# Second cross-attention: P as the stationary operand of P times V, and GpSimd sharing the int8 rounding

### What is the reference?

```python
# x: (4, 256, 512), ctx_4096: (4, 1601, 512)
x = x + _L0_xattn_ref(_layernorm(x), ctx_4096, ...)
x = x + _L0_ffn_ref(_layernorm(x), ...)
x = x + _L1_xattn_ref(_layernorm(x), ctx_4096, ...)       # the change acts here
x = x + _L1_ffn_ref(_layernorm(x), rmsnorm_weight, Wg, Wu, Wd)

# _L1_xattn_ref: H, KV, HD = 16, 4, 96, so G = 4 query heads share one key/value head
hidden = concat([context, latents])                       # 1857 keys
q, k, v = latents @ Wq.T, hidden @ Wk.T, hidden @ Wv.T
scores = einsum('bkgqd,bksd->bkgqs', q, k) / sqrt(96)
out = einsum('bkgqs,bksd->bkgqd', softmax(scores), v)
return out.reshape(...) @ Wo.T

# _L1_ffn_ref quantizes its weights on the fly, Wg and Wu (1376, 512), Wd (512, 1376):
ws = max(max(abs(W), axis=1) / 127, 1e-8)
Wq = clip(round(W / ws), -127, 127)
```

### Which lines change?

P times V has its operands exchanged. For each of the four heads the 128x128 block of P is stationary and V moves: the high part of P meets high and low V in one matmul of 194 columns, and the low part of P meets high V in one of 97. All four heads of the high part go first, then the low part. The output has queries on partitions and lies in two banks for all groups, two heads to a bank, with the sums for high and low V side by side; TensorE's turning of O falls away, ScalarE's copy grows from 97x512 to 128x776, and VectorE gets one more addition of 128x384 per group. As there is one set of banks, P times V of a group waits until ScalarE has copied that of the group before. The turn of the normalized output moves to step 13 and takes a bank in the ring of the maxima.

In `Int8Weights`, VectorE rounds the first tile of a weight group, and GpSimd the second tile (ten groups have one) one step later, after its own subtraction.

```diff
-            for n in range(G["n"]):
-                part = self.raw_of(g)[:, n * G["width"]:(n + 1) * G["width"]]
-                ins = dve.tensor_scalar(part, part, self.winv[0:G["rows"], G["first"] + n:G["first"] + n + 1],
-                                        self.ROUND, ALU.mult, ALU.add)
-            ins.then_inc(self.s_wq, 1)
+            self.rounded(dve, g, 0).then_inc(self.s_wq, 1)
+
+    def rounded(self, eng, g, n):
+        G = self.groups[g]
+        part = self.raw_of(g)[:, n * G["width"]:(n + 1) * G["width"]]
+        return eng.tensor_scalar(part, part, self.winv[0:G["rows"], G["first"] + n:G["first"] + n + 1], self.ROUND,
+                                 ALU.mult, ALU.add)
...
+    def on_pool(self, pool, e):
+        if e - self.ROUNDED - 1 in self.begins:
+            g = self.begins.index(e - self.ROUNDED - 1)
+            if self.groups[g]["n"] == 2:
+                pool.wait_ge(self.s_step, 3 * (g + 1))
+                self.rounded(pool, g, 1).then_inc(self.s_wq1, 1)
...
                 pe.wait_ge(self.s_wq, g + 1)
+                wait(pe, self.s_wq1, self.in_pairs(g))
...
             if t == TO + 1 and g:
-                here.append(("O", g - 1, 0, OT + (g - 1) % 2, None))
-            if t == TO + 3 and g:
-                here.append(("A", g - 1, 0, OT + (g - 1) % 2, None))
+                here.append(("O", g - 1, 0, None, None))
             if t == TS + 2 and g + 1 < G:
                 here.append(turn_of("S", g + 1, 0))
+            if t == TS + 3 and g:
+                here.append(turn_of("A", g - 1, 0))
...
-        oT = [psum[0:VW, OT + i, :] for i in range(2)]
+        o_ps = psum[:, OT:OT + R // PER, 0:PER * 2 * VW]
...
             def take_output(g):
                 act.wait_ge(s_pv, (g + 1) * T)
-                wait(act, s_tr, g)
-                act.activation(o_sb[:, :], oT[g % 2], ACT.Copy).then_inc(s_otc, 1)
+                wait(act, s_norm, g)
+                act.activation(o_sb[:, :, :], o_ps, ACT.Copy).then_inc(s_otc, 1)
...
                     elif kind == "O":
-                        dve.wait_ge(s_tr, g + 1)
-                        o = psum[:, bank, 0:R * VW].rearrange("p (r n) -> p r n", r=R)
-                        after(dve.reciprocal(rec[:, :], o[:, :, HD]))
+                        dve.wait_ge(s_otc, g + 1)
+                        o = o_sb[:, :, :].rearrange("p b (r s n) -> p (b r) s n", r=PER, s=2)
+                        after(dve.reciprocal(rec[:, :], o[:, :, 0, HD]))
+                        after(dve.tensor_tensor(o[:, :, 1, 0:HD], o[:, :, 0, 0:HD], o[:, :, 1, 0:HD], ALU.add))
...
-                elif kind == "O":
-                    pe.wait_ge(s_otc, g + 1)
-                    for r in range(R):
-                        ins = pe.transpose(psum[:, bank, r * VW:(r + 1) * VW], o_sb[:, r * P:(r + 1) * P],
-                                           id32[0:VW, 0:VW])
-                    ins.then_inc(s_tr, 1)
...
                 if t == 0:
-                    wait(pe, s_alo, g - 1)
+                    wait(pe, s_otc, g)
                 pe.wait_ge(s_exp, e + 1)
-                passes = ((1, 0), (0, 0), (0, 1))
-                for o, (vp, pp) in enumerate(passes):
+                for pp, parts in ((0, 2), (1, 1)):
                     if pp == 1:
                         pe.wait_ge(s_plo, e + 1)
-                    ins = pe.matmul(oT[g % 2], v1[0:n, vp, t, g, :], p16[0:n, e % NP, pp, :], start=t == 0 and o == 0,
-                                    stop=t == T - 1 and o == len(passes) - 1)
+                    for r in range(R):
+                        b, k = divmod(r, PER)
+                        at = k * 2 * VW
+                        ins = pe.matmul(psum[:, OT + b, at:at + parts * VW], p16[0:n, e % NP, pp, r * OWN:(r + 1) * OWN],
+                                        v1[0:n, 0:parts, t, g, :], start=t == 0 and pp == 0 and k == 0,
+                                        stop=t == T - 1 and pp == 1 and k == PER - 1)
                 ins.then_inc(s_pv, 1)
...
-            project(0, known // 4)
-            take_turn(closing[0])
-            project(known // 4, known // 2)
+            project(0, known // 2)
```

More of the change, by code:

```diff
@@ L1201, in begin @@
         self.s_raw = [sem(f"raw{k}") for k in range(self.NRAW)]
-        self.s_pad, self.s_step, self.s_wq = (sem(n) for n in ("pad", "scale_step", "wq"))
+        self.s_pad, self.s_step, self.s_wq, self.s_wq1 = (sem(n) for n in ("pad", "scale_step", "wq", "wq_second"))
         self.s_turned, self.s_placed, self.s_flip, self.s_flipped, self.s_scales = (
@@ L1267, in on_dve, with in_pairs @@
             g = self.begins.index(e - self.ROUNDED)
-            G = self.groups[g]
-            for n in range(G["n"]):
-                part = self.raw_of(g)[:, n * G["width"]:(n + 1) * G["width"]]
-                ins = dve.tensor_scalar(part, part, self.winv[0:G["rows"], G["first"] + n:G["first"] + n + 1],
-                                        self.ROUND, ALU.mult, ALU.add)
-            ins.then_inc(self.s_wq, 1)
+            self.rounded(dve, g, 0).then_inc(self.s_wq, 1)
[4 more added lines that the diff above has]
+                                 ALU.mult, ALU.add)
+    def in_pairs(self, g):
+        return sum(G["n"] == 2 for G in self.groups[:g + 1])
+    def on_pool(self, pool, e):
[4 more added lines that the diff above has]
+                self.rounded(pool, g, 1).then_inc(self.s_wq1, 1)
     def on_act(self, act, e):
@@ L1353, in attention1 @@
             if t == TO + 1 and g:
-                here.append(("O", g - 1, 0, OT + (g - 1) % 2, None))
-            if t == TO + 3 and g:
-                here.append(("A", g - 1, 0, OT + (g - 1) % 2, None))
+                here.append(("O", g - 1, 0, None, None))
             if t == TS + 2 and g + 1 < G:
                 here.append(turn_of("S", g + 1, 0))
+            if t == TS + 3 and g:
+                here.append(turn_of("A", g - 1, 0))
             plan.append(here)
-    closing = [(kind, G - 1, 0, OT + (G - 1) % 2, None) for kind in "OA"]
+    closing = [(kind, G - 1, 0, OT, None) for kind in "OA"]
+    PER = 2
     ctx = ExitStack()
@@ L1374, in attention1 @@
         xn = sb("xn", [P, TT, D], F32)
-        o_sb = outputs(2 * COLS).bitcast(F32)[0:VW, :]
+        o_sb = outputs(2 * R * 2 * VW).bitcast(F32).rearrange("p (b n) -> p b n", b=R // PER)
         stats, mv = sb("stats", [P, TT, 6], F32), sb("mv", [P, TT, 2], F32)
@@ L1393, in attention1 @@
         s_st, s_exp, s_plo, s_pv = sem("st"), sem("exp"), sem("p_lo"), sem("pv")
-        s_otc, s_tr, s_norm = sem("oT_taken"), sem("o_turned"), sem("normed")
+        s_otc, s_norm = sem("o_taken"), sem("normed")
         s_a, s_ahi, s_alo, s_y = sem("attn_turned"), sem("aT_hi"), sem("aT_lo"), sem("y")
@@ L1438, in _ @@
                     split_wo(WO_AHEAD + k // 3, k % 3)
+                side.on_pool(pool, e)
         def key_pieces(m):
@@ L1592, in take @@
                     elif kind == "O":
-                        dve.wait_ge(s_tr, g + 1)
-                        o = psum[:, bank, 0:R * VW].rearrange("p (r n) -> p r n", r=R)
-                        after(dve.reciprocal(rec[:, :], o[:, :, HD]))
+                        dve.wait_ge(s_otc, g + 1)
+                        o = o_sb[:, :, :].rearrange("p b (r s n) -> p (b r) s n", r=PER, s=2)
+                        after(dve.reciprocal(rec[:, :], o[:, :, 0, HD]))
+                        after(dve.tensor_tensor(o[:, :, 1, 0:HD], o[:, :, 0, 0:HD], o[:, :, 1, 0:HD], ALU.add))
                         settle()
                         dve.tensor_tensor(attn[:, g * R * HD:(g + 1) * R * HD].rearrange("p (r d) -> p r d", r=R),
-                                          o[:, :, 0:HD],
+                                          o[:, :, 1, 0:HD],
                                           rec[:, :].rearrange("p (r o) -> p r o", o=1).to_broadcast([P, R, HD]),
@@ L1682, in take_turn @@
                         pe.wait_ge(s_red, g0 * JOBS + k0 + 1)
+                    elif kind0 == "S":
+                        pe.wait_ge(s_shc, g0 + 1)
                     else:
-                        pe.wait_ge(s_shc, g0 + 1)
+                        pe.wait_ge(s_alo, g0 + 1)
                 if kind == "M":
@@ L1695, in take_turn @@
                     ins.then_inc(s_sh, 1)
-                elif kind == "O":
-                    pe.wait_ge(s_otc, g + 1)
-                    for r in range(R):
-                        ins = pe.transpose(psum[:, bank, r * VW:(r + 1) * VW], o_sb[:, r * P:(r + 1) * P],
-                                           id32[0:VW, 0:VW])
-                    ins.then_inc(s_tr, 1)
-                else:
+                elif kind == "A":
                     pe.wait_ge(s_norm, g + 1)
```

### What did one profiled run look like?

The page is one execution under the profiler, slowest core; times in us unless marked ns, Lnnn a source line. Parts: engine busy times, 40 slices in busy tenths (PEclk is TensorE's granted clock), DMA queues, the critical chain, the costliest instruction groups (busy, mean ns, idle before and its releaser), DMA issues. The chain is left out here.

```text
span 420.8 us, 7675 instructions; the slowest of 8 cores (417.2 to 420.8 us)
## 1 busy us (share of the span) xinstructions
PE 385.8 (92%) x3033; PEld 182.5 (43%) x3033; DVE 293.4 (70%) x466; ACT 256.8 (61%) x390; POOL 213.8 (51%) x251
## 2 busy tenths in 40 slices
PE   5889999999999999999998998898988998999896
PEld 2435723233333333333335547744444554555443
DVE  3679687987888787872026555979869989980174
ACT  2754267776767676769735225346767795898152
POOL 4015044976946676672120007577878665598020
PEclk9998999999999999999999999999999999999999
DMA  7965740020111112100000013530323222301400
GB/s 202 296 151 165 175 152 2 5 74 25 51 51 51 43 35 74 53 2 2 0 2 2 2 49 106 218 104 4 128 65 88 80 85 67 102 19 53 134 2 25
DMA packets 15791, 30.97 MB, mean 74 GB/s; under 512 B 2095, under 2 KB 5449, under 8 KB 15721
## 3 DMA queue, kind: packets, MB, share of 16 engines
q1 hardware_dynamic: 15755, 30.48, 24.5%
HBM read 28.86 MB, written 1.62 MB: 72 GB/s over the span
## 5 line engine op out<-in xcount | busy, mean ns | idle before, releaser
L584 DVE TENSOR_REDUCE a_mpart<-a_ps 128x2 f32<-128x1024 f32 x96 | 113.7, 1220 | 19.0 <-PE a_ps L746 17.8
L496 ACT ACTIVATE a_p<-a_ps 128x1024 f32<-128x1024 f32 (+1 forms) x104 | 104.7, 1022 | 32.4 <-PE a_ps L773 30.7
L1434 POOL TENSOR_TENSOR loan<-loan 128x512 f16<-128x512 f32 (+1 forms) x60 | 71.6, 1203 | 29.2 <-ACT loan L1521 28.2
L787 PE MATMUL a_ps<-a_p,a_v 128*32 128x256 f32 (+1 forms) x832 | 66.2, 391 | 0.2 <-ACT a_p L496 0.2
L1717 PE MATMUL a_ps<-a_q,a_k 98*128 98x512 f16 (+1 forms) x180 | 48.8, 379 | 0.0
L1575 DVE TENSOR_REDUCE a_mpart<-a_ps 128x1 f32<-128x512 f32 (+1 forms) x64 | 38.9, 634 | 13.8 <-PE a_ps L1688 13.2
L1731 PE MATMUL a_ps<-loan,a_v 128*97 128x512 f16 (+1 forms) x180 | 48.2, 378 | 0.1
L1520 ACT ACTIVATE loan<-a_ps 128x512 f32<-128x512 f32 (+1 forms) x60 | 36.5, 608 | 18.5 <-PE a_ps L1731 15.8
L773 PE MATMUL a_ps<-a_q,a_k 64*128 64x512 f16 (+1 forms) x208 | 40.7, 388 | 0.9 <-ACT a_p L496 0.8
L746 PE MATMUL a_ps<-a_k,a_q 64*128 64x512 f16 (+1 forms) x224 | 33.8, 334 | 4.2 <-ACT a_p L496 3.2
L1521 ACT ACTIVATE loan<-a_ps 128x512 f16<-128x512 f32 (+1 forms) x60 | 36.5, 608 | 0.0
(11 more groups left out here) (250 smaller groups left out, 609.5 us busy)
## 6 DMA issues: line engine op xcount, KB each, us to landing
a_k<-in_ctxT SPq DMA_DIRECT2D x4, 800.5 KB, 13.9
a_aT<-in_wq SPq DMA_DIRECT2D x12, 256.0 KB, 2.6
a_stage<-in_wo SPq DMA_DIRECT2D x12, 256.0 KB, 2.9
f_raw<-in_Wd SPq DMA_DIRECT2D x4, 688.0 KB, 7.2
f_raw<-in_Wg SPq DMA_DIRECT2D x5, 512.0 KB, 3.5
f_raw<-in_Wu SPq DMA_DIRECT2D x5, 512.0 KB, 3.7
a_v<-in_wq SPq DMA_DIRECT2D x2, 512.0 KB, 12.5
a_v<-in_wo SPq DMA_DIRECT2D x1, 1024.0 KB, 6.1
```

Of the source, the lines that this page charges most:

```text
L496: act.activation(p_buf[0:n, e % NP, :, :], psum[0:n, bank:bank + 2, :], ACT.Exp, scale=float(HD) ** -0.5).then_inc(s_exp, 1)
L584: ins = dve.tensor_reduce(parts[:, :, m], psum[:, bank:bank + 2, 0:ln], AX, ALU.max)
L787: ins = pe.matmul(oT[row:row + VW, :], v_all[0:n, t, s * NG + g, :], p_buf[0:n, e % NP, s, r * QL:(r + 1) * QL], start=t == 0, stop=t == T ...
L1434: pool.tensor_tensor(p16[0:n, buf, 1, :], p32[0:n, buf, :], p16[0:n, buf, 0, :], ALU.subtract).then_inc(s_plo, 1)
```

### How fast was the old version?

| | |
|---|---|
| time, median of 3 runs | 421.38 us (421.13 to 422.87) |
| time of the profiled execution | 422.61 us |
| its span, slowest core (all cores) | 420.8 us (417.2 to 420.8) |
| granted TensorE clock over the span | 0.996 to 1.0 of full speed |
| busy: PE / DVE / ACT / POOL | 92% / 70% / 61% / 51% |
| first and last start of a P times V matmul | 287.2 and 389.8 us |

### What happened to the run time?

New time over old: 0.9901, so faster.

| | before | after |
|---|---|---|
| time, median (runs) | 421.35 us (4) | 418.0 us (4; 416.94 to 418.29) |
| ratio to before, 95% interval | | 0.9901 [0.9876, 0.9926] |
| time of the profiled execution | 422.61 us | 418.29 us |
| its span, slowest core (all cores) | 420.8 us (417.2 to 420.8) | 416.2 us (413.2 to 416.2) |
| busy PE / DVE / ACT / POOL | 92 / 70 / 61 / 51% | 91 / 70 / 62 / 53% |

The kernel is faster by 3.35 us in the medians; the ratio of 0.9901 is 4.2 us of 422, and its interval goes from 3.1 to 5.2 us. The median span of a core went from 418.4 us to 414.0.

What follows compares the result with a forecast made beforehand. VectorE bounds each group's first ten steps, TensorE later ones, with ScalarE close behind in the last group. Terms -1.5 - 1 - 3 + 1 = -4.5 us, less a little in the tail, gave 416.5 us, range 413 to 420.5.

Steps and rivals of the forecast that it cites:

- VectorE's relief: VectorE in the second attention: ten roundings of 0.84 us leave for GpSimd, 8.4 us; 3 us counted back.
- P times V on TensorE: Second attention's 60 steps: matmuls of 194 and 97 columns, four of each, take 0.63 us a step instead of 0.66.
- The gain from it, 1.5 us: Shorter P times V on TensorE: 0.03 us a step, about 2 us in all, 1.5 us counted as some steps aren't TensorE's.
- Four additions of 0.5 us on VectorE: VectorE's new work on the output: four additions of some 0.5 us, set against the ten roundings that leave.
- The output's turns: TensorE's 16 turns of O, 2.0 us busy, fall away; 1 us counted as gain.
- the border: Three group borders: ScalarE's four larger copies and the wait for them, with one set of banks, cost 1 us.
- The rival of the prediction: P times V: weight loads don't hide, low P comes late; 0.8 us a step, about 425 us; chance of slower 0.08.

### Why was the prediction right, and which terms were off?

The prediction was 416.5 us (413 to 420.5), faster; measured were 418.0 us against 421.35, ratio 0.9901 [0.9876, 0.9926]. Its direction and its range held. That its sum of 4.5 us came within 1.2 us of the 3.35 measured (0.3 us of the 4.2 by the ratio) is luck: its errors cancelled.

**The cause.** VectorE sets the length of steps 20 to 25 and 35 to 40 of the loop's 60, in which it is idle for 0.2 of 11.4 and of 10.9 us, and ten roundings were taken from it. With the second rounding on GpSimd alone the kernel took 0.9947 of the time before, 2.2 us less; with P times V exchanged alone it took 1.0007; with both 0.9901, 4.2 us less. So half of the gain is VectorE's relief, and the exchange brings the other half only once that is there. With both, steps 20 to 25 and 35 to 40 of the 60 took 10.7 and 9.8 us instead of 11.4 and 10.9, steps 25 to 35 took 15.7 instead of 16.9, and the last group 18.4 instead of 19.9. In those last two stretches TensorE had had no idle time, and there shorter blocks on TensorE do pay. What held the gain at this size is the other half of the cause: the exchange put VectorE's output step on inputs in SBUF, where it waits for GpSimd, and in cores without a fall of the clock steps 5 to 25 were 1.2 us longer with both (40.7 us) than with the rounding alone (39.5).

**P times V on TensorE, predicted at 0.63 us a step and a gain of 1.5 us.** The size was wrong by far: a step took 0.515 us instead of 0.649. The estimate set a floor of 0.065 us under a matmul of 97 columns because of its weight load, taken from the busy time of a run of 128x128 matmuls divided by their count. The starts in the trace are 55 to 59 ns apart in that run, and in the changed kernel 42 to 43 ns for 97 columns and 85 ns for 194: weight loads of 128 columns were hidden entirely. The Trainium skill, "TensorE: Matmul & The Clock Gate", section "Back-to-back issue gap", gives columns / 2.4 + 2.5 ns for an isolated matmul at full clock, 43 and 83 ns here; the trace agrees. For a stream of weight loads and matmuls the same section gives about 81 ns at 128 columns and calls the formula too short there; the 55 to 59 ns of this trace don't bear that out, and the measurement decides.

**The gain from it, 1.5 us, came out about right by luck.** It was to be most of 2 us; in truth TensorE had 7.7 us less to do and the kernel had little of it, since TensorE set the pace in part of the steps only. In the last group, which has no maxima, the exchange alone gave 2.0 us, all that 14 steps of 0.13 us can give. In the 45 steps before it, it took as much back: TensorE's waits for the maxima went from 6 to about 10.5 us. The counter-test: four matmuls a step fewer on top of the change, 10.3 us of TensorE, took off 2 us (415.99 us). That VectorE and TensorE set the pace in turns the prediction had right, from TensorE at 8.37 and VectorE at 9.83 of 10 us in one window; but of the first ten steps of a group VectorE fills only the second five, and those of the first group not (idle 2.5 of 10.2 us there).

**VectorE's relief, predicted at 3 us.** The rounding alone gave 2.2 us (2.5 us in the loop), which is this term. Ten roundings left, some 8 us of busy time as said. But the 0.84 us of one, which the prediction took for work, is a mean with waits in it: one takes 0.47 us when GpSimd is idle, and up to 1.42 us when GpSimd is at work, at whose end it then hangs (it ends 0.28 us behind it each time). Some 4.7 us of the 8 are work.

**Four additions of 0.5 us on VectorE, 2 us in all.** Beside the size of P times V this was the step that failed: it cost 5.3 us. The exchange puts the output through SBUF, and the multiplication, which read PSUM and took 0.557 us each time before, took 1.07 us in the mean and up to 1.4, and the addition 0.79 us in the mean: 7.5 us for four groups in place of 2.2, at a point where VectorE is already late. Of the 8 us that left VectorE, only 3.4 are missing from its busy time (293.4 to 290.0 us). Unhindered the addition is 0.53 us, so some 3.2 of the 5.3 us are waits for GpSimd, operation by operation. With addition, division and multiplication replaced by one reduction, which never waits, the median core of the changed kernel was 1.6 us faster, and that of the exchange alone 2.1 us. In steps 5 to 40 of cores without a fall of the clock it was 1.6 and 2.4 us, of which 0.6 us is work left out and the rest is waiting.

**The output's turns (1 us) and the border (1 us against).** The wait of TensorE at a border for the one set of banks was 0.2 us in all in the changed kernel and 0.6 in the exchange alone, less than feared. The turns saved can't be told apart from P times V by these runs; together with it they are the exchange.

**The clock was not in the sum.** See the last section; an estimate from its rows is 0.7 us against the change.

**The rival of the prediction**, that eight weight loads a step don't hide and the low part of P comes late, is refuted: the loads hid, and with GpSimd's rounding cut to 8 of 512 columns the kernel was at 417.87 us, where the change is at 418.0; only the last group was 0.4 us shorter.

### What carries over to other kernels?

Before shortening one engine's part of a pipelined loop, find the stretch in which that engine really sets the pace; here TensorE had no idle time in steps 25 to 35 and from 40 on, nearly all that was gained by it lies there, and 7.7 us of its time bought 2. A change that sends a result through SBUF instead of PSUM can make VectorE's work on it up to 2.5 times as long if GpSimd is at work all the time, and it does so where the timetable has no slack; the reduction of 768 elements from SBUF had no such wait, the rounding, which has one tensor in SBUF too, had it. A mean duration of such an operation is then not its work: take the shortest. For the time of short matmuls, take the distance of their starts, and not busy time over count.

### What did the runs show of the hardware that was not expected?

**VectorE waiting for GpSimd, down to the smallest operation.** In the kernel before already, the operation of 128x2 elements (line 1263) takes 0.17 us at its shortest and 0.99 at its longest, as it too has to wait for GpSimd's subtraction of 1.2 us. The rounding of 128x512 elements (line 1271) takes 0.47 us in the 72 cases of 160 in which GpSimd was idle at its start, and up to 1.42 us in the others. A reduction of 768 elements beside the same GpSimd takes 953 to 969 ns.

**Granted clock.** In some cores TensorE's granted clock falls to half (1.2 GHz of 2.4) for 3.4 us near 284 us. In the 5 us before it TensorE was busy 3.35 us; cores 4 and 6 of the kernel before had the same 3.35 us and no fall, so why one core has it and another not these traces don't show. It cost 1.2 us: of the cores of the kernel before, the three that had it took 9.4 or 9.5 us for steps 0 to 5 and the five others 8.2. With the exchange there are more such falls. The mean granted clock of a core is 0.9973 before (124 core records), 0.9979 with the rounding alone, 0.9951 with the change and 0.9925 with the exchange alone. A fall of 3.4 us to half is 0.0041 of the span, so the change has about half a fall more than before in each core, the exchange alone more than one; at 1.2 us each these are 0.7 and 1.4 us, by estimate. TensorE with shorter blocks and the same waits is idle for a larger share, which fits; that this brings the falls is not shown.

**A fall of the clock that gains time.** In the changed kernel, five cores had a fall in steps 10 to 15 and took 11.0 or 11.1 us for them instead of 10.4, but 10.7 us instead of 12.1 for steps 20 to 25. Over steps 5 to 25 they took 40.1 to 40.3 us, and the three others 40.7. The delay shifts VectorE's operations against GpSimd's, and they meet less often: over these steps the roundings took 4.9 us instead of 5.6, and the addition and multiplication 0.91 and 0.93 us instead of 1.48 and 1.39. The exchange alone has the same: 41.5 us for steps 5 to 25 (12.1 for steps 20 to 25) in the two cores with a fall in steps 10 to 15, and 42.4 (13.8) in the three without a fall. The 15.5 us of the other three cores are something else, a fall within the stretch itself, which cost 1.7 us. Core 0 had it, core 1 not, and VectorE's work there was the same in both (13.6 us busy):

```profile
core 0: us, PE busy (x) PEld busy (x) DVE busy (x) ACT busy (x) POOL busy (x), PEclk, DMA share, GB/s
325.00:330.00 5.00, 4.39 (x26) 2.41 (x25) 4.75 (x10) 2.17 (x4) 1.50 (x2) 0.58 0.08 30
```

```profile
core 1: us, PE busy (x) PEld busy (x) DVE busy (x) ACT busy (x) POOL busy (x), PEclk, DMA share, GB/s
325.00:330.00 5.00, 3.66 (x34) 2.50 (x35) 4.89 (x10) 2.43 (x6) 2.47 (x3) 1.00 0.00 0
```
